# Splitting the loads of T between two issuing engines, from matrix 4 on

## The chip, the cores and the metric

The kernel runs on one core of one Trainium2 chip. The metric is the device time of one execution in microseconds (us). Three timed executions of the kernel before gave 187.58, 187.60 and 187.79 us, median 187.60. Beside them one execution was profiled; all rows come from it.

## What is computed

Each of 16 matrices x[b] (512 x 512, float32) is multiplied from the left by a matrix chosen from a table of 100 by an index, and added to the product:

```python
def _L0_cond_ref(x, fwd_steps, T):
    Tb = T[fwd_steps - 1]
    return jnp.einsum('bij,bjk->bik', Tb, x)
x = x + _L0_cond_ref(x, itok_B_1_98, L0_cond_T)
```

## The kernel before

The sum x + T x is computed as (T + I) x. Work goes matrix by matrix, in two buffers (`SLOTS = 2`): matrix b uses slot b % 2 of x, T, y and of TensorE's accumulators. Float32 precision comes from three products of rounded parts: T and x are each split into a high part (`Tt_hi`, `x_hi`) and a rest (`Tt_lo`, `x_lo`), and TensorE adds hi x hi, hi x lo and lo x hi. That makes 4 row blocks of 12 matmuls, 48 for a matrix, all issued in `product` (line 265).

For a matrix b the engines do this, each in its own program order:

- SyncE (SP) issues every load and store of the loop. `reload(b, s)` (line 213) reads the index (`picked`, line 195), waits until `x_lo` of matrix b - 2 is made (line 217), issues x (1 MB, line 199), waits until T of matrix b - 2 is transposed (line 221), and issues T as four groups of 32 partitions (256 KB each, line 204; a row of a group is 128 floats, so each piece is 512 bytes). Then `store` (line 207) waits for the finished y and issues it (1 MB, line 210).
- GpSimd (POOL) waits for the four groups of T and adds the identity on its diagonal (`add_identity`, line 184). It does nothing else after the start.
- VectorE (DVE), `stage` (line 487), waits for that addition, transposes T in four blocks (line 469), and makes `Tt_lo` (line 484) and `x_lo` (line 477) in between.
- ScalarE (ACT), `stage` (line 412), rounds x of the next matrix to `x_hi` (line 390), rounds T's blocks to `Tt_hi` (line 400) and takes finished blocks out of the accumulators (line 410).
- TensorE (PE), `stage` (line 267), multiplies. In the first row block it reads `x_lo` from the ninth matmul on, and the second half of `x_lo` from the eleventh.

Matrix 0 is loaded in another layout and transposed on TensorE; matrices 1 to 3 are loaded ahead of the loop. The order of the work around the change is written out by hand:

```python
sp.wait_ge(x_lo_ready, (b - 1) * HALVES)
load_x(b, s)
if used_before:
    sp.wait_ge(Tt_ready, (b - 2) * C)
load_T(t, s)
```

Of the kernel before, what the change touches and what calls it, by code (L numbers as in the profile page):

```python
# [34 lines left out]
BLK = 32  # L35
# [3 lines left out]
def cond_resid_kernel(nc: bass.Bass, x: bass.AP, itok: bass.AP, T: bass.AP, out: bass.AP):  # L39
    B, D, _ = x.shape  # L40
    K = T.shape[0]

    C = D // P
# [3 lines left out]
    HALVES = 2  # L47
    HC = C // HALVES
    SLOTS = 2
# [3 lines left out]
    TURNS = (B - SLOTS) // SLOTS  # L53
# [5 lines left out]
    T_cols = T.rearrange("t (a s) (g n) -> t g a s n", a=BLK, g=G)  # L59
# [4 lines left out]

    out_rows = out.rearrange("b (m r) k -> b m r k", r=C)

    def lanes(g):
        return slice(g * BLK, (g + 1) * BLK)

    def halves(half):  # L70
        return slice(half * HC, (half + 1) * HC)

    ctx = ExitStack()
    with ctx:
        def sb(name, shape, dt):
            return ctx.enter_context(nc.sbuf_tensor(name, shape, dt))

        def sem(name):
            return ctx.enter_context(nc.semaphore(name))
# [8 lines left out]
        T_sb = [sb(f"T_sb{s}", [P, D // BLK, C * BLK], F32) for s in range(SLOTS)]  # L88
# [12 lines left out]
        itok_sb = sb("itok_sb", [1, B], itok.dtype)  # L101

        def Tt0_ps(r):
# [2 lines left out]
            bank = acc_ps[0][:, C - 1] if r == 1 else acc_ps[1][:, r - 1]  # L106
            return bank.rearrange("p (c m) -> p c m", c=C)

        def diagonal_of_T0(r):
            return T0_rows[:, r, (C - 1 - r) * P:(C - r) * P]  # L110

# [4 lines left out]
        MOVED, T_MOVED = 16, 16 * G  # L116
        x_loaded = [sem(f"x_loaded{s}") for s in range(SLOTS)]
        T_loaded = [sem(f"T_loaded{s}") for s in range(SLOTS)]
        y_stored = [sem(f"y_stored{s}") for s in range(SLOTS)]

        T0_loaded = [sem(f"T0_loaded{r}") for r in range(C)]
# [2 lines left out]
        itok_loaded = sem("itok_loaded")  # L124
# [6 lines left out]
        Tt_ready = sem("Tt_ready")  # L131
# [7 lines left out]
        x_lo_ready = sem("x_lo_ready")  # L139
# [9 lines left out]
        def own_diagonal(s):  # L149

            whole = T_sb[s][:]
            partitions, (slot, _), column = whole.ap
            return bass.AP(tensor=whole.tensor, offset=whole.offset,
                           ap=[partitions, [D // BLK * column[0], P * BLK // D], [slot + column[0], D // BLK]])
# [3 lines left out]
        @block.gpsimd  # L158
        def _(pool):
            nc.gpsimd.memset(identity[:], 0.0).then_inc(zeroed, 1)  # L160
            pool.wait_ge(zeroed, 1)
            nc.gpsimd.affine_select(out=identity[:], in_=identity[:], compare_op=ALU.not_equal, fill=1.0,
                                    base=0, pattern=[[-1, P]], channel_multiplier=1).then_inc(identity_ready, 1)
            nc.gpsimd.memset(diagonal_mask[:], 0.0).then_inc(mask_built, 1)
            pool.wait_ge(identity_ready, 1)

            for g in range(G):
                pool.wait_ge(mask_built, g + 1)
                nc.gpsimd.affine_select(out=diagonal_mask[:], in_=diagonal_mask[:], compare_op=ALU.not_equal,
                                        fill=1.0, base=-g * (BLK + P * BLK // D),  # L170
                                        pattern=[[-1, P * BLK // D], [0, D // BLK]],
                                        channel_multiplier=1).then_inc(mask_built, 1)

            for r in range(1, C):
                pool.wait_ge(T0_loaded[r], MOVED)
                own = diagonal_of_T0(r)
                nc.gpsimd.tensor_tensor(own, own, identity[:], ALU.add).then_inc(T0_rest_ready, 1)  # L177
            pool.wait_ge(mask_built, G + 1)

            def add_identity(s, loads):  # L180

                pool.wait_ge(T_loaded[s], T_MOVED * loads)
                mask = diagonal_mask[:].rearrange("p (a s) -> p a s", s=D // BLK)
                nc.gpsimd.tensor_tensor(own_diagonal(s), own_diagonal(s), mask, ALU.add).then_inc(T_ready, 1)  # L184

            with pool.Fori(0, TURNS) as turn:
                for s in range(SLOTS):
                    add_identity(1 - s, turn + 1)
            add_identity(1, TURNS + 1)

        @block.sync
        def _(sp):
            def picked(b):

                t = sp.value_load(itok_sb[0:1, bass.ds(b, 1)], min_val=1 - K, max_val=K)  # L195
                return bass.ds((t + (K - 1)) % K, 1)

            def load_x(b, s):
                sp.dma_start(x_sb[s][:], x_rows[bass.ds(b, 1)].rearrange("o p c k -> (o p) c k")
                             ).then_inc(x_loaded[s], 16)  # L200

            def load_T(t, s):
                for g in range(G):
                    sp.dma_start(T_sb[s][lanes(g)], T_cols[t, g].rearrange("o a h n -> (o a) h n")  # L204
                                 ).then_inc(T_loaded[s], 16)

            def store(b, s):

                sp.wait_ge(y_ready, (b + 1) * C)
                sp.dma_start(out_rows[bass.ds(b, 1)].rearrange("o m r k -> (o m) r k"), y_sb[s][:]  # L210
                             ).then_inc(y_stored[s], 16)

            def reload(b, s, used_before=True):

                t = picked(b)
# [9 lines that stand above are left out]
            sp.dma_start(itok_sb[:], itok.rearrange("(a n) -> a n", a=1)).then_inc(itok_loaded, 16)  # L225
            sp.wait_ge(itok_loaded, MOVED)
            t = bass.ds((sp.value_load(itok_sb[0:1, 0:1]) + (K - 1)) % K, 1)  # L227
            for r in range(C):
                sp.dma_start(T0_rows[:, r], T_rows[t, :, C - 1 - r].rearrange("o m j -> (o m) j")  # L229
                             ).then_inc(T0_loaded[r], 16)  # L230
                if r == 0:
                    sp.dma_start(x_sb[0][:, halves(1)], x0_rows[:, halves(1)]).then_inc(x0_right_loaded, 16)  # L232
            load_T(picked(1), 1)
            load_x(1, 1)
            reload(2, 0, used_before=False)
            reload(3, 1)
            sp.wait_ge(y_ready, C)
            sp.dma_start(out0_rows, y_sb[0][:]).then_inc(y_stored[0], 16)
            reload(4, 0)
            store(1, 1)  # L240
            with sp.Fori(1, RELOAD_TURNS) as turn:
                for s in range(SLOTS):
                    b = turn * SLOTS + s
                    reload(b + 3, 1 - s)
                    store(b, s)
            reload(B - 1, 1)
            store(B - 4, 0)
            store(B - 3, 1)
            store(B - 2, 0)

            for r in range(C - 1):
                sp.wait_ge(y_ready, (B - 1) * C + r + 1)
                sp.dma_start(out_rows[B - 1, :, r], y_sb[1][:, r]).then_inc(y_stored[1], 16)
            sp.wait_ge(last_right_ready, 1)
            sp.dma_start(out_rows[B - 1, :, C - 1, RIGHT], y_sb[1][:, C - 1, RIGHT]).then_inc(last_right_stored, 16)

            sp.wait_ge(y_stored[0], MOVED * B // SLOTS)
            sp.wait_ge(y_stored[1], MOVED * (B // SLOTS - 1 + C - 1))
            sp.wait_ge(last_left_stored, MOVED)
            sp.wait_ge(last_right_stored, MOVED)  # L260
# [205 lines left out]
        def _(dve):  # L466
# [41 lines left out]
            dve.wait_ge(identity_ready, 1)  # L508
            dve.wait_ge(T0_loaded[0], MOVED)
            own = diagonal_of_T0(0)  # L510
            nc.vector.tensor_tensor(own, own, identity[:], ALU.add).then_inc(T0_ready, 1)
            rest_of_x0(1).then_inc(x_lo_ready, 1)
# [57 lines left out]
```

## Time and profile before

| | before |
|---|---|
| median of three timed executions | 187.60 us (187.58 to 187.79) |
| the profiled execution | 188.29 us, its span 186.5 us |
| PE busy | 182.1 us, 98% of the span |
| DVE busy | 139.1 us, 75% |
| ACT busy | 101.6 us, 54% |
| POOL busy | 11.9 us, 6% |
| bytes moved | 50.40 MB, mean 270 GB/s |

The profiled execution took 1.79 us more than its span (start and end of the program), and 0.69 us more than the median. A row of the timeline gives start and length in us, engine, line, operation, output and inputs, the number of merged instructions, and in brackets the idle time of the engine before it with what ended it. PE's matmuls overlap, so a row of four that starts 0.23 us after another is one gapless stream.

### The profile page before, as it was taken

To read this page: it belongs to the slowest core of one execution; us is meant where nothing else is said; L and a number is where in the kernel's file an instruction comes from. 1 tells how busy PE (TensorE), PEld (TensorE's weight loads), DVE (VectorE), ACT (ScalarE), POOL (GpSimd) and SP (SyncE) were. 2 spreads that over 40 slices of the span, in tenths; PEclk is the share of its full clock that TensorE was granted. 3 is DMA by queue.
4 is the path that set the end of the run, shared out by engine and by line. 5 is a ranking of instruction groups with operands and counts; after the bars stand their busy time and mean duration, and the time that the engine had idled before them with its cause. 6 is when DMAs were issued, how large, how long until landed. Compare 5 with 4: busy or idle time off the path is not lost.

```text
span 186.5 us, 2703 instructions
## 1 busy us (share of the span) xinstructions
PE 182.1 (98%) x816; PEld 150.4 (81%) x816; DVE 139.1 (75%) x163; ACT 101.6 (54%) x163; POOL 11.9 (6%) x29
## 2 busy tenths in 40 slices
PE   7999999999999999999999999999999999999993
PEld 7677888788888888888888888888888888888883
DVE  0826979996978969596996969797978889695000
ACT  4345648574756555484655557475738464563220
POOL 4111010101001010100001010101001010100000
PEclk9999999999999999999999999999999999999999
DMA  4999999999999999999999999999999999550623
GB/s 158 327 214 386 228 306 226 368 224 377 249 328 308 293 346 248 376 200 365 259 297 306 287 349 242 368 235 364 244 331 289 293 332 215 207 216 0 254 83 113
DMA packets 38231, 50.40 MB, mean 270 GB/s; under 512 B 1618, under 2 KB 32594, under 8 KB 34514
## 3 DMA queue, kind: packets, MB, share of 16 engines
q1 hardware_dynamic: 37810, 49.68, 96.2%
q10 hardware_dynamic: 416, 0.66, 1.1%
q8 instruction: 2, 0.03, 0.1%
q14 instruction: 3, 0.02, 0.1%
HBM read 33.55 MB, written 16.78 MB: 270 GB/s over the span
## 4 chain that ended last, share of the span: by engine, by line
PE 79%; issue 6%; DMA 6%; DVE 4%; SPq 3%; POOL 1%; ACT 0%; POOLq 0%; DVEq 0%
PE acc_ps L265 79%; DMA T_sb<-in_L_cond_T_dram 4%; DVE Tt_sb L469 2%; DMA out_dram<-y_sb 1%; DVE x_lo L477 1%; SPq L204 1%; SPq L229 1%; DMA itok_sb<-in_itok_B_dram 1%; DVE Tt_lo L484 1%; POOL T_sb L184 1%; ACT y_sb L410 0%; SPq L195 0%; SPq L232 0%; SPq L227 0%; DVE y_sb L546 0%
## 5 line engine op out<-in xcount | busy, mean ns | idle before, releaser
L265 PE MATMUL acc_ps<-x_hi,Tt_hi 128*128 128x512 f32 x252 | 93.4, 390 | 0.1
L265 PE MATMUL acc_ps<-x_lo,Tt_hi 128*128 128x512 f32 x252 | 90.9, 390 | 0.1
L469 DVE STREAM_TRANSPOSE Tt_sb<-T_sb 128x512 f32<-128x512 f32 x60 | 66.0, 1124 | 19.8 <-POOL T_sb L184 19.8
L265 PE MATMUL acc_ps<-x_hi,Tt_lo 128*128 128x512 f32 x252 | 70.5, 390 | 0.0
L400 ACT CAST Tt_hi<-Tt_sb 128x512 fp32r<-128x512 f32 x60 | 37.4, 623 | 44.1 <-DVE Tt_sb L469 44.1
L265 PEld LDWEIGHTS acc_ps<-x_hi,Tt_hi 128*128 128x128 f32 x252 | 47.3, 188 | 10.9 <-ACT Tt_hi L395 0.8
L265 PEld LDWEIGHTS acc_ps<-x_lo,Tt_hi 128*128 128x128 f32 x252 | 47.2, 188 | 10.1 <-DVE x_lo L477 0.6
L265 PEld LDWEIGHTS acc_ps<-x_hi,Tt_lo 128*128 128x128 f32 x252 | 47.1, 188 | 9.7
L410 ACT COPY y_sb<-acc_ps 128x512 f32<-128x512 f32 x59 | 34.4, 584 | 25.6 <-PE acc_ps L265 25.6
L484 DVE TENSOR_TENSOR Tt_lo<-Tt_sb,Tt_hi 128x512 fp32r<-128x512 f32 x60 | 40.4, 675 | 4.8 <-ACT Tt_hi L400 3.3
L477 DVE TENSOR_TENSOR x_lo<-x_sb,x_hi 128x1024 fp32r<-128x1024 f32 x30 | 36.7, 1228 | 0.0
L390 ACT CAST x_hi<-x_sb 128x1024 fp32r<-128x1024 f32 x31 | 32.4, 1049 | 1.5 <-DMA x_sb<-in_x_dram 1.5
L184 POOL TENSOR_TENSOR T_sb<-T_sb,diagonal_mask 128x128 f32<-128x128 f32 x15 | 8.0, 530 | 142.5 <-DMA T_sb<-in_L_cond_T_dram 142.5
L546 DVE COPY y_sb<-acc_ps 128x256 f32<-128x256 f32 x1 | 0.4, 425 | 12.0 <-DMA out_dram<-y_sb 12.0
L499 DVE TENSOR_TENSOR x_lo<-x_sb,x_hi 128x512 fp32r<-128x512 f32 x4 | 2.9, 751 | 4.1 <-ACT x_hi L390 4.1
L369 PE MATMUL acc_ps<-idle_operand 128*128 128x128 f32 x20 | 4.6, 429 | 1.0 <-DVE idle_operand L505 1.0
L369 PEld LDWEIGHTS acc_ps<-idle_operand 128*128 128x128 f32 x20 | 4.3, 331 | 1.0 <-DVE idle_operand L505 1.0
L395 ACT CAST Tt_hi<-acc_ps 128x512 fp32r<-128x512 f32 x3 | 1.8, 589 | 5.3 <-PE acc_ps L316 5.3
L484 DVE TENSOR_TENSOR Tt_lo<-acc_ps,Tt_hi 128x512 fp32r<-128x512 f32 x3 | 2.0, 678 | 3.3 <-ACT Tt_hi L395 3.3
L405 ACT COPY y_sb<-acc_ps 128x512 f32<-128x512 f32 x4 | 2.4, 589 | 0.8 <-PE acc_ps L265 0.7
L177 POOL TENSOR_TENSOR T_rows<-T_rows,identity 128x128 f32<-128x128 f32 x3 | 1.8, 586 | 5.6 <-DMA T_rows<-in_L_cond_T_dram 5.5
L316 PEld LDWEIGHTS acc_ps<-identity,T_rows 128*128 128x128 f32 x12 | 1.4, 140 | 0.8 <-POOL T_rows L177 0.6
(27 smaller groups left out, 19.8 us busy)
## 6 DMA issues: line engine op xcount, KB each, us to landing
T_sb<-in_L_cond_T_dram SPq DMA_DIRECT2D x60, 256.0 KB, 7.7
x_sb<-in_x_dram SPq DMA_DIRECT2D x15, 1024.0 KB, 9.1
out_dram<-y_sb SPq DMA_DIRECT2D x15, 1024.0 KB, 10.3
T_rows<-in_L_cond_T_dram SPq DMA_DIRECT2D x4, 256.0 KB, 4.6
out_dram<-y_sb SPq DMA_DIRECT2D x3, 256.0 KB, 2.5
x_sb<-in_x_dram ACTq DMA_DIRECT2D x1, 512.0 KB, 3.3
x_sb<-in_x_dram SPq DMA_DIRECT2D x1, 512.0 KB, 4.2
out_dram<-y_sb ACTq DMA_DIRECT2D x1, 128.0 KB, 1.9
```

Of the source, the lines that this page charges most:

```text
L184: nc.gpsimd.tensor_tensor(own_diagonal(s), own_diagonal(s), mask, ALU.add).then_inc(T_ready, 1)
L204: sp.dma_start(T_sb[s][lanes(g)], T_cols[t, g].rearrange("o a h n -> (o a) h n")).then_inc(T_loaded[s], 16)
L265: return nc.tensor.matmul(acc_ps[s][:, r], T_part[s][:, r, c], x_part[s][:, c], start=first, stop=last)
L369: nc.tensor.matmul(acc_ps[1][:, C - 1, 0:P], idle_operand[:], idle_operand[:], start=True, stop=True)
L390: nc.scalar.copy(x_hi[s][:, cs], x_sb[s][:, cs]).then_inc(x_hi_ready, 1)
L400: nc.scalar.copy(Tt_hi[s][:, r], Tt_sb[:, r]).then_inc(Tt_hi_ready, 1)
L405: nc.scalar.copy(y_sb[0][:, C - 1 - r], acc_ps[0][:, r]).then_inc(y_ready, 1)
L410: nc.scalar.copy(y_sb[s][:, r], acc_ps[s][:, r]).then_inc(y_ready, 1)
L469: nc.vector.transpose(Tt_sb[:, r].rearrange("p c (a h) -> p h c a", a=BLK), T_sb[s][:, r::C].rearrange("p h (n c) -> p h c n", n=BLK)).the ...
L477: nc.vector.tensor_tensor(x_lo[s][:, cs], x_sb[s][:, cs], x_hi[s][:, cs].bitcast(F32), ALU.subtract).then_inc(x_lo_ready, 1)
L484: nc.vector.tensor_tensor(Tt_lo[s][:, r], whole, Tt_hi[s][:, r].bitcast(F32), ALU.subtract).then_inc(Tt_lo_ready, 1)
L499: return nc.vector.tensor_tensor(x_lo[0][:, c], x_sb[0][:, c], x_hi[0][:, c].bitcast(F32), ALU.subtract)
```

## The change

From matrix 4 on, T's four groups are divided. SyncE issues groups 0 and 1 whole and the first 16 partitions of group 2; GpSimd issues group 3 whole and the other 16 partitions of group 2, on its own queue and with a semaphore of their own. SyncE now issues its share of T ahead of x, where x was ahead of T. GpSimd's loop now reads the index, waits for the slot, issues its two DMAs, waits for its share and for SyncE's, and only then adds the identity. Matrices 0 to 3 are loaded as before.

```diff
+        WHOLE, FIRST, SECOND = slice(0, BLK), slice(0, BLK // 2), slice(BLK // 2, BLK)
+        SP_SHARE = ((0, WHOLE), (1, WHOLE), (2, FIRST))
+        OTHER_SHARE = ((3, WHOLE), (2, SECOND))
...
-            def add_identity(s, loads):
-
-                pool.wait_ge(T_loaded[s], T_MOVED * loads)
+            def add_identity(s, moved):
+
+                pool.wait_ge(T_loaded[s], moved)
...
-            with pool.Fori(0, TURNS) as turn:
+            def reload_T(b, s):
+
+                t = pool.value_load(itok_sb[0:1, bass.ds(b, 1)])
+                t = bass.ds((t + (K - 1)) % K, 1)
+                pool.wait_ge(Tt_ready, (b - 2) * C)
+                for g, part in OTHER_SHARE:
+                    nc.gpsimd.dma_start(T_sb[s][lanes(g, part)], T_cols[t, g][:, part].rearrange("o a h n -> (o a) h n")
+                                        ).then_inc(T_share_loaded[s], 16)
+
+            pool.wait_ge(itok_loaded, MOVED)
+            add_identity(1, T_MOVED)
+            add_identity(0, T_MOVED)
+            add_identity(1, T_MOVED * 2)
+            with pool.Fori(1, TURNS) as turn:
                 for s in range(SLOTS):
-                    add_identity(1 - s, turn + 1)
-            add_identity(1, TURNS + 1)
+                    reload_T(turn * SLOTS + 2 + s, s)
+                    pool.wait_ge(T_share_loaded[s], MOVED * len(OTHER_SHARE) * turn)
+                    add_identity(s, turn * (MOVED * len(SP_SHARE)) + T_MOVED * (s + 1))
...
+            def reload_share(b, s):
+
+                t = picked(b)
+                sp.wait_ge(Tt_ready, (b - 2) * C)
+                for g, part in SP_SHARE:
+                    sp.dma_start(T_sb[s][lanes(g, part)], T_cols[t, g][:, part].rearrange("o a h n -> (o a) h n")
+                                 ).then_inc(T_loaded[s], 16)
+
+                sp.wait_ge(x_lo_ready, (b - 1) * HALVES)
+                load_x(b, s)
...
-            reload(4, 0)
+            reload_share(4, 0)
             store(1, 1)
             with sp.Fori(1, RELOAD_TURNS) as turn:
                 for s in range(SLOTS):
                     b = turn * SLOTS + s
-                    reload(b + 3, 1 - s)
+                    reload_share(b + 3, 1 - s)
                     store(b, s)
-            reload(B - 1, 1)
+            reload_share(B - 1, 1)
```

GpSimd's loop before, one turn (two matrices); ISA rows set registers, and what an instruction waits for stands in brackets:

```order
L186 ISA
L184 TENSOR_TENSOR T_sb<-T_sb,diagonal_mask 128x8x16 [waits T_loaded1]
L184 TENSOR_TENSOR T_sb<-T_sb,diagonal_mask 128x8x16 [waits T_loaded0]
L186 REGISTER_ALU
L186 COMPARE_AND_BRANCH
```

GpSimd's loop now, the first half of a turn (one matrix):

```order
L204 ISA
L193 TENSOR_LOAD itok_sb
L195 REGISTER_ALU
L197 ISA [waits Tt_ready]
L197 DMA T_sb<-in_L_cond_T_dram 32x16x128
L197 ISA
L197 DMA T_sb<-in_L_cond_T_dram 16x16x128
L207 REGISTER_ALU
L187 ISA [waits T_share_loaded0]
L189 TENSOR_TENSOR T_sb<-T_sb,diagonal_mask 128x8x16 [waits T_loaded0]
```

The addition for a matrix now stands behind two DMA issues of the same engine, and the issues for the next matrix stand behind this addition. SyncE's loop before, from the waits of one matrix to the first group of T (three more groups follow, then the store):

```order
L217 ISA
L199 ISA [waits x_lo_ready]
L199 DMA x_sb<-in_x_dram 128x2048
L221 ISA
L204 ISA [waits Tt_ready]
L204 DMA T_sb<-in_L_cond_T_dram 32x16x128
```

SyncE's loop now, the same place through the store:

```order
L237 ISA [waits Tt_ready]
L237 DMA T_sb<-in_L_cond_T_dram 32x16x128
L237 ISA
L237 DMA T_sb<-in_L_cond_T_dram 32x16x128
L237 ISA
L237 DMA T_sb<-in_L_cond_T_dram 16x16x128
L240 ISA
L218 ISA [waits x_lo_ready]
L218 DMA x_sb<-in_x_dram 128x2048
L229 ISA [waits y_ready]
L229 DMA out_dram<-y_sb 128x2048
```

SyncE issues five DMAs for a matrix where it issued six, and x has moved behind T.

## Rows read from the trace of the kernel before

**Rows 1.** Page: busy time of the engines; granted clock and DMA share in 40 slices.
```profile
PE 182.1 (98%) x816; PEld 150.4 (81%) x816; DVE 139.1 (75%) x163; ACT 101.6 (54%) x163; POOL 11.9 (6%) x29
...
PEclk9999999999999999999999999999999999999999
DMA  4999999999999999999999999999999999550623
```
**Rows 2.** Groups by line, PE's and ACT's, from 33 to 183 us: xcount | busy us, mean ns | idle before.
```profile
L265 PE MATMUL acc_ps<-x_lo,Tt_hi 128*128 128x512 f32 x218 | 78.5, 390 | 0.1
...
L390 ACT CAST x_hi<-x_sb 128x1024 fp32r<-128x1024 f32 x26 | 27.3, 1049 | 0.0
```
**Rows 3.** Timeline of PE: first four matmuls on x_lo of matrices 2, 4 and 15.
```profile
32.27 1.49 PE L265 MATMUL acc_ps<-x_lo,Tt_hi 128*128 128x512 f32 x4
...
54.50 1.07 PE L265 MATMUL acc_ps<-x_lo,Tt_hi 128*128 128x512 f32 x4
...
174.18 1.07 PE L265 MATMUL acc_ps<-x_lo,Tt_hi 128*128 128x512 f32 x4
```
**Rows 4.** Timeline of POOL: additions for matrices 3, 4, 6 and 15.
```profile
33.80 0.54 POOL L184 TENSOR_TENSOR T_sb<-T_sb,diagonal_mask 128x128 f32<-128x128 f32 x1 [7.45 <-DMA T_sb<-in_L_cond_T_dram]
45.40 0.53 POOL L184 TENSOR_TENSOR T_sb<-T_sb,diagonal_mask 128x128 f32<-128x128 f32 x1 [11.06 <-DMA T_sb<-in_L_cond_T_dram]
...
66.49 0.53 POOL L184 TENSOR_TENSOR T_sb<-T_sb,diagonal_mask 128x128 f32<-128x128 f32 x1 [9.90 <-DMA T_sb<-in_L_cond_T_dram]
...
160.93 0.53 POOL L184 TENSOR_TENSOR T_sb<-T_sb,diagonal_mask 128x128 f32<-128x128 f32 x1 [10.31 <-DMA T_sb<-in_L_cond_T_dram]
```
**Rows 5.** Timeline of DVE: x_lo's second half for matrix 4, last transpose of matrix 5.
```profile
51.24 1.23 DVE L477 TENSOR_TENSOR x_lo<-x_sb,x_hi 128x1024 fp32r<-128x1024 f32 x1
...
63.02 1.14 DVE L469 STREAM_TRANSPOSE Tt_sb<-T_sb 128x512 f32<-128x512 f32 x1
```
**Rows 6.** Timeline of SP's queue: issues for matrix 7, and the store behind them.
```profile
63.31 0.35 SPq L199 DMA_DIRECT2D x_sb<-in_x_dram  x1
64.39 4.50 SPq L204 DMA_DIRECT2D T_sb<-in_L_cond_T_dram  x4
69.07 3.29 SPq L210 DMA_DIRECT2D out_dram<-y_sb  x1
```
**Rows 7.** DMA issues of the page, KB each, median us to landing; then T_sb's and x_sb's landing.
```profile
x_sb<-in_x_dram SPq DMA_DIRECT2D x15, 1024.0 KB, 9.1
...
T_rows<-in_L_cond_T_dram SPq DMA_DIRECT2D x4, 256.0 KB, 4.6
...
L204 SPq DMA_DIRECT2D T_sb<-in_L_cond_T_dram x60: 563/606/3333, 6.1 to 152.1; - x60
...
DMA to landing us min/median/max: 5.4/7.7/11.6
...
DMA to landing us min/median/max: 3.3/9.1/10.2
```
**Rows 8.** The chain of waits: SP reads an index and computes T's address.
```profile
5.21 0.29 SPq L195
...
5.84 0.10 SPq L204
```
**Rows 9.** Windows of 1 us: us, busy of PE, PEld, DVE, ACT, POOL, PEclk, DMA share, GB/s.
```profile
66.00:67.00 1.00, 1.00 (x6) 0.81 (x6) 0.00 (x0) 0.25 (x1) 0.51 (x1) 1.00 1.06 442
...
70.00:71.00 1.00, 1.00 (x6) 0.84 (x5) 1.00 (x2) 1.00 (x3) 0.00 (x0) 1.00 1.17 186
```
**Rows 10.** Groups of DVE by shape, whole span: two kinds of the loop, one of the start.
```profile
L469 DVE STREAM_TRANSPOSE Tt_sb<-T_sb 128x512 f32<-128x512 f32 x60 | 66.0, 1124 | 19.8 <-POOL T_sb L184 19.8
L484 DVE TENSOR_TENSOR Tt_lo<-Tt_sb,Tt_hi 128x512 fp32r<-128x512 f32 x60 | 40.4, 675 | 4.8 <-ACT Tt_hi L400 3.3
...
L516 DVE CAST x_hi<-x_sb 128x512 fp32r<-128x512 f32 x1 | 0.4, 427 | 0.1
```
**Rows 11.** Timeline of the start: ScalarE's table load, the costliest set-up step of an engine.
```profile
1.18 1.28 ACT L390 ACT_TABLE_LOAD   x1 [1.18 <-PEq L559]
```

More of the change, by code:

```diff
@@ L65, in cond_resid_kernel, with lanes @@
     out_rows = out.rearrange("b (m r) k -> b m r k", r=C)
-    def lanes(g):
-        return slice(g * BLK, (g + 1) * BLK)
+    def lanes(g, part=slice(0, BLK)):
+        return slice(g * BLK + part.start, g * BLK + part.stop)
     def halves(half):
@@ L118, in cond_resid_kernel @@
         T_loaded = [sem(f"T_loaded{s}") for s in range(SLOTS)]
+        T_share_loaded = [sem(f"T_share_loaded{s}") for s in range(SLOTS)]
         y_stored = [sem(f"y_stored{s}") for s in range(SLOTS)]
```

## The prediction

> **What bounds the kernel now.** I read the page first. TensorE is busy 98% of the span at a granted clock of 9 tenths or more in every slice [rows 1], 1.00 in the windows [rows 9] (2.4 GHz, the higher of its two levels), and the DMA engines are busy 9 tenths in nearly every slice until the last matrices are loaded [rows 1]. So two resources are near full, and the question is which one the other waits for. The groups by line decide that: from 33 us to 183 us the group of matmuls that reads `x_lo` has 0.1 us of idle time before it in all, and the two other kinds have none [rows 2]. The timeline gives the pace: the first matmul on `x_lo` starts at 54.50 us in matrix 4 and at 174.18 us in matrix 15, so 11 matrices of 48 matmuls take 119.68 us, 10.88 us each and 0.2267 us a matmul, with no gap [rows 3]. **TensorE is the bound from 33 us to the end**; loads only have to keep ahead of it.
>
> How far ahead are they? The critical part of a load is T: GpSimd's addition starts when T's last group has landed, and DVE needs the time from there to the second half of `x_lo`, which TensorE needs at its eleventh matmul. For matrix 4 the addition starts at 45.40 us [rows 4] and `x_lo` is complete at 51.24 + 1.23 = 52.47 us [rows 5]: 7.07 us. TensorE wants it two matmuls after 54.50, at 54.95 us [rows 3]. The addition could thus start as late as 47.88 us: 2.48 us in hand. For matrix 15 the latest start is 119.68 us later, 167.56 us, and the row says 160.93 us: 6.63 us in hand. That matrix 2 shows the one stall (1.49 us for four matmuls that take 1.07 us elsewhere [rows 3]) bears this out: 0.42 us, before anything that the change touches is issued. ScalarE never waited for x after 33 us: its casts of x have 0.0 us of idle time before them [rows 2].
>
> **The change, part by part.**
>
> *SyncE's issues.* Four issues for matrix 7 took 4.50 us, from 64.39 to 68.89 us, the store following at 69.07 [rows 6]. That is 1.13 us a group, 2.8 us for two groups and a half: 1.7 us of issue time less for each matrix. It is worth nothing by itself, as SyncE's issues delay nobody on TensorE's path.
>
> *x behind T.* x of matrix 7 was issued at 63.31 us. Now it waits for the last transpose (63.02 + 1.14 = 64.16 us [rows 5]) and for SyncE's share of T: about 64.4 + 2.8 = 67.2 us, 3.9 us later. At the longest landing seen for x, 10.2 us [rows 7], it is there at 77.4 us. Behind it stand two casts (1.05 us each [rows 2]), a cast and a copy of half that size between them (1.05 us together, an estimate by their size) and one subtraction (1.23 us [rows 5]), 4.4 us, so `x_lo` at about 82 us. TensorE needs it at 54.95 + 3 x 10.88 = 87.6 us. Cost nothing; the cover is 5 us. What is late next, if it were later, is ScalarE's copy of finished blocks, which stands behind the wait for x; its accumulators have a whole matrix to spare.
>
> *T's groups on two queues.* In stretches in which T moves the rate falls to 186 GB/s, against 442 GB/s in one with x and y [rows 9]. Whether two queues at once lift that, no row shows: between no change (T lands as now) and half the time for T. Either way TensorE gains nothing, because it waits for no T: below, the bound on a gain is the 0.1 us of idle time that is left after 33 us.
>
> *GpSimd's new loop.* This is the part that can cost. Before, the addition was all it did. Now its issues for matrix m+1 stand behind the addition for matrix m, which itself waits for the landing of m. The wait for the slot will mostly be over by then: matrix 5's last transpose ends at 64.16 us, matrix 6's addition starts at 66.49 us [rows 4, 5]. So the share is not issued once the slot is free but some 3.5 us later. GpSimd now runs a round: addition 0.53 us [rows 4], index and address (SyncE needs 5.84 - 5.21 = 0.63 us for the same [rows 8]), then w us from its first issue until both pieces have landed. **One round is 1.16 + w, and it must not exceed TensorE's 10.88 us for long.** It starts after matrix 3's addition (33.80 + 0.54 = 34.34 us [rows 4]), so the addition for matrix 4 can start at 34.97 + w, and for matrix 15 at 47.73 + 12 w. With the latest start of 167.56 us this allows **w up to 9.99 us**; each us above costs 12 us, as there are 12 rounds.
>
> No row shows w, for GpSimd issues no DMA here. The nearest rows are T's groups on SyncE's queue: 5.4 us at the least from issue to landing, 7.7 us in the median, 11.6 us at the most, and the same 256 KB with an emptier queue 4.6 us [rows 7]. A second issue behind the first adds 1.13 us at the loop's rate, 3.33 us at the longest issue seen [rows 7]. So w lies between 4.6 + 1.1 = 5.7 us and 11.6 + 3.3 = 14.9 us; at the upper end the cost would be 12 x 4.9 = 59 us, at the lower nothing. The median of SyncE's rows with one more issue gives 8.8 us. I take 7 us, below that, since GpSimd's queue holds nothing else, where T on SyncE's queue stands behind 1 MB of x issued 1.1 us ahead [rows 6]. A round is then 8.2 us and costs nothing.
>
> A page of the Trainium skill prices this: "DMA: Bandwidth & Descriptors", section "Anatomy of one DMA — SWDGE (gpsimd) path", puts a GpSimd DMA at about 2.0 us plus its bytes at 436 GB/s. By it the two pieces would take some 4.9 us one after the other, an estimate, and the sum would be the same.
>
> *Fixed costs.* One queue, two semaphores and a few register steps more at the start: from 0 to 1.28 us, the costliest set-up step of an engine that the trace has [rows 11]. I take 0.1 us or less, as register steps are the nearest (0.10 us in SyncE's row [rows 8]).
>
> **Sum:** 0 on TensorE's path, so the profiled execution stays at its 188.29 us and its span at 186.5. The median of the timed runs was 0.69 us below that execution, and there I forecast **187.6 us, no change**. A difference under 0.2% (0.4 us) can't be told from none here.
>
> **The rivals.**
>
> *GpSimd's round trip is too long (slower).* If building GpSimd's two DMAs takes it several us, or its share moves slowly beside SyncE's queue, w passes 9.99 us and TensorE runs out of T in the late matrices first. At w = 11 us: 12 x 1.01 = 12 us more, about 200 us; at 10.2 us 2.5 us more, about 190. For it: T's groups have taken up to 11.6 us to land. Against it: the median, the queue of its own, and GpSimd's 6% load [rows 1]. Chance 0.13.
>
> *GpSimd kept from issuing by VectorE (slower).* From the end of the addition DVE has work for up to 9.7 us: four transposes and four rests of T [rows 10], two subtractions of x [rows 5]. If its work kept GpSimd from writing what its DMAs need, the share would go out only after that: a round of about 0.53 + 9.7 + 7.7 = 17.9 us. From matrix 4 at 45 us, as now, matrix 15's addition would start at 45 + 11 x 17.9 = 242 us against 167.56: some 74 us more, about 262 us. Against it: such a lock would have to hold for the loop's own operations, transposes of 1124 ns and two-input operations of 675 ns for 512 elements; the one faster copy (427 ns) is in the start [rows 10]. Chance 0.03. The rule stands in the Trainium skill, page "SBUF — State Buffer", section "SBUF: two separate sides": while VectorE runs an operation in a mode that takes two ports, GpSimd can't write descriptors. The row of the copy is the only one here that could be of that kind, and nothing in the loop is.
>
> *A small price (slower).* Set-up at the start, or a first GpSimd DMA that is late once by more than the 12.9 us which matrix 4 allows it (47.88 - 34.97): 0.4 to 2.4 us, 188 to 190 us. Chance 0.12.
>
> *Faster.* T earlier by several us would have to help TensorE. It has 0.1 us to give back after 33 us, and the 0.42 us before that are out of reach; below 187.2 us it needs most of both. Chance 0.06.
>
> *The change moves nothing.* The share is issued late, behind the addition, and T lands when it did before. The time is the forecast's, 187.6 us; I count about a third of its chance to this case.
>
> **How the numbers follow.** No change 0.66, slower 0.13 + 0.03 + 0.12 = 0.28, faster 0.06. The range goes from 187.2 us (all gaps closed) to 190.0 us (the small price in full, or w barely too long). Outside it lie most of the first rival, the second, and a little below: about 0.18.
>
> **What would show it.** Right: TensorE's idle time after 33 us stays near 0.1 us; matrices stay 10.88 us apart; additions of T come no later than 47.88 us for matrix 4 and 167.56 us for matrix 15; GpSimd's rounds stay under 10.88 us with w of 6 to 9 us; x lands within some 14 us of the last transpose. Wrong: matmuls waiting for `x_lo` or `Tt_hi`, with GpSimd's additions a fixed round apart that exceeds 10.88 us; or a later first instruction on all engines. If the time falls by 0.4 us or more, the premise that TensorE waits for nothing is wrong.

## The result, and the profile after

The change is slower: six executions took 194.67 to 202.44 us, median 198.07, against 187.69 (187.47 to 189.04) before; the ratio is 1.037, 95% interval 1.032 to 1.042. Executions of the change differ from each other far more than before's do. The ratio counts those near the fastest; the profile is of the slowest (202.44 us, span 199.9), so sizes read from it are at the upper end.

First the page of the change: busy engines, the chain that ended last by engine (the share of the span that each had in it), TensorE's group on `x_lo` (its idle time and what ended it stand last), and the issues of T with KB and median us to landing.

```profile
PE 185.8 (93%) x816; PEld 149.6 (75%) x816; DVE 138.7 (69%) x163; ACT 101.9 (51%) x163; POOL 27.5 (14%) x54
...
DMA 67%; issue 13%; SPq 6%; DVE 3%; PE 3%; POOLq 3%; POOL 2%; ACT 0%
...
L295 PE MATMUL acc_ps<-x_lo,Tt_hi 128*128 128x512 f32 x252 | 93.1, 394 | 9.3 <-DVE x_lo L507 9.2
...
T_sb<-in_L_cond_T_dram SPq DMA_DIRECT2D x36, 256.0 KB, 5.2
T_sb<-in_L_cond_T_dram POOLq DMA_DIRECT2D x12, 256.0 KB, 8.4
...
T_sb<-in_L_cond_T_dram POOLq DMA_DIRECT2D x12, 128.0 KB, 10.2
```

The same chain in the kernel before:

```profile
PE 79%; issue 6%; DMA 6%; DVE 4%; SPq 3%; POOL 1%; ACT 0%; POOLq 0%; DVEq 0%
```

Where [rows 2] had 0.1 us of idle time before the matmuls on `x_lo`, there are now 9.3 us, nearly all ended by VectorE's `x_lo`, and the chain of waits is made of transfers of T (65% of the span), not of TensorE. TensorE's busy time grew as well, by 3.7 us for the same 816 matmuls; the granted clock is 1.00 over the span in both, and what else filled it stays open. SyncE's groups of T land faster than before (5.2 us against 7.7 [rows 7]); GpSimd's pieces land after 8.4 and 10.2 us, and from the second round on the addition starts 0.1 to 0.2 us after the last one.

The timeline of GpSimd shows the round that the prediction described: addition, two issues, wait, addition.

```profile
44.53 0.52 POOL L189 TENSOR_TENSOR T_sb<-T_sb,diagonal_mask 128x128 f32<-128x128 f32 x1 [7.88 <-DMA T_sb<-in_L_cond_T_dram]
45.78 1.21 POOL L197 DMA_DIRECT2D T_sb<-in_L_cond_T_dram  x2 [0.73 <-issue]
59.12 0.53 POOL L189 TENSOR_TENSOR T_sb<-T_sb,diagonal_mask 128x128 f32<-128x128 f32 x1 [12.13 <-DMA T_sb<-in_L_cond_T_dram]
...
146.10 1.21 POOL L197 DMA_DIRECT2D T_sb<-in_L_cond_T_dram  x2 [0.65 <-issue]
154.63 0.54 POOL L189 TENSOR_TENSOR T_sb<-T_sb,diagonal_mask 128x128 f32<-128x128 f32 x1 [7.33 <-DMA T_sb<-in_L_cond_T_dram]
...
180.78 0.53 POOL L189 TENSOR_TENSOR T_sb<-T_sb,diagonal_mask 128x128 f32<-128x128 f32 x1 [10.20 <-DMA T_sb<-in_L_cond_T_dram]
```

And SyncE's queue in the first of these stretches:

```profile
42.95 2.51 SPq L237 DMA_DIRECT2D T_sb<-in_L_cond_T_dram  x3
45.72 0.59 SPq L218 DMA_DIRECT2D x_sb<-in_x_dram  x1
46.50 0.37 SPq L229 DMA_DIRECT2D out_dram<-y_sb  x1
```

Additions for matrices 4 to 15 run from 44.53 to 180.78 us, 136.25 us for 11 rounds, **12.39 us a round** against TensorE's 10.88. Without the addition (0.53) and about 0.73 to the first issue, w, the time from GpSimd's first issue until the share is there, is 11.1 us. The last addition is 13.2 us later than the latest harmless start, 167.56 us; the span is 13.4 us longer. So the loss is this round and little else. The issues themselves are short, 1.21 us for both. What stands out is their moment: GpSimd's share goes out at 45.78 us, 2.8 us after SyncE's share, just as SyncE issues 1 MB of x (45.72) and the 1 MB store (46.50). This round has the longest w, 13.3 us. In the ten rounds after it the share goes out 0.5 to 4.8 us behind x, and w is 8.5 to 12.9 us; it is shortest where the share is furthest behind x (x at 141.31 us, the share at 146.10, the addition at 154.63), though a share 4.3 us behind x still took 11.4 us.

### The profile page after: what moved, and what is told of

Its sections match the earlier page's. It is cut to its first block, busy times and chain, and to the rows that moved or that the text cites. A ratio compares the mean times of both kernels' runs of the same rounds, so it can differ in the third digit from the quotient of the medians.

```text
span 199.9 us, 2788 instructions
## 1 busy us (share of the span) xinstructions
PE 185.8 (93%) x816; PEld 149.6 (75%) x816; DVE 138.7 (69%) x163; ACT 101.9 (51%) x163; POOL 27.5 (14%) x54
## 2 busy tenths in 40 slices
DMA packets 30359, 50.40 MB, mean 252 GB/s; under 512 B 1810, under 2 KB 23570, under 8 KB 26642
## 4 chain that ended last, share of the span: by engine, by line
DMA 67%; issue 13%; SPq 6%; DVE 3%; PE 3%; POOLq 3%; POOL 2%; ACT 0%
DMA T_sb<-in_L_cond_T_dram 65%; SPq L223 4%; PE acc_ps L295 3%; POOL T_sb L189 2%; DVE Tt_sb L499 2%; DMA out_dram<-y_sb 1%; POOLq L193 1%; DVE x_lo L507 1%; POOLq L197 1%; SPq L259 1%; DMA itok_sb<-in_itok_B_dram 1%; DVE Tt_lo L514 1%; SPq L218 1%; SPq L214 0%; POOL T_sb L197 0%
## 5 line engine op out<-in xcount | busy, mean ns | idle before, releaser
L295 PE MATMUL acc_ps<-x_lo,Tt_hi 128*128 128x512 f32 x252 | 93.1, 394 | 9.3 <-DVE x_lo L507 9.2
L295 PEld LDWEIGHTS acc_ps<-x_lo,Tt_hi 128*128 128x128 f32 x252 | 46.6, 188 | 22.1 <-DVE x_lo L507 13.0
L514 DVE TENSOR_TENSOR Tt_lo<-Tt_sb,Tt_hi 128x512 fp32r<-128x512 f32 x60 | 39.9, 665 | 3.3 <-ACT Tt_hi L430 1.3
L197 POOL DMA_DIRECT2D T_sb<-in_L_cond_T_dram x24 | 14.6, 615 | 9.1 <-issue 9.1
## 6 DMA issues: line engine op xcount, KB each, us to landing
out_dram<-y_sb SPq DMA_DIRECT2D x15, 1024.0 KB, 12.9
T_sb<-in_L_cond_T_dram POOLq DMA_DIRECT2D x12, 128.0 KB, 10.2
```

Of the source, the lines that this page charges most:

```text
L197: nc.gpsimd.dma_start(T_sb[s][lanes(g, part)], T_cols[t, g][:, part].rearrange("o a h n -> (o a) h n")).then_inc(T_share_loaded[s], 16)
L295: return nc.tensor.matmul(acc_ps[s][:, r], T_part[s][:, r, c], x_part[s][:, c], start=first, stop=last)
L514: nc.vector.tensor_tensor(Tt_lo[s][:, r], whole, Tt_hi[s][:, r].bitcast(F32), ALU.subtract).then_inc(Tt_lo_ready, 1)
```

## The experiments

The theory: GpSimd's issue for a matrix stands behind the landing of the one before; one round has to fit one matrix, and w is too long for that. The rivals are named in the expectations. Where an interval is given, it is of the ratio to the kernel before on the same chip; the other medians, of four executions each, stand without one.

**Issue the share before the addition.** The issue no longer stands behind the addition; the last turn is written out behind the loop:

```diff
+            reload_T(4, 0)
-            with pool.Fori(1, TURNS) as turn:
+            with pool.Fori(1, TURNS - 1) as turn:
...
-                    reload_T(turn * SLOTS + 2 + s, s)
+                    reload_T(turn * SLOTS + 3 + s, 1 - s)
                     pool.wait_ge(T_share_loaded[s], MOVED * len(OTHER_SHARE) * turn)
                     add_identity(s, turn * (MOVED * len(SP_SHARE)) + T_MOVED * (s + 1))
+            last = TURNS - 1
+            reload_T(B - 1, 1)
...
```

> GpSimd issues its share of T for matrix m+1 before it adds the identity for matrix m, so the issue waits for the slot alone. Theory (a round of addition, index, issue and landing on GpSimd is the bound, 0.53 + 0.7 + 11.1 = 12.4 us): two shares are in flight, the round no longer closes over one matrix; additions come at TensorE's pace, 10.9 us apart, TensorE is gapless after 33 us, 187.5 to 188.5 us, though a share still takes 9 to 12 us to land. Rival 1 (x behind T is what costs): still 194 to 198 us. Rival 2 (two queues at once slow all transfers, so that T as a whole comes too late wherever it is issued): additions more than 11 us apart, over 191 us.

Measured: 188.75 us, ratio 1.001 (0.996 to 1.007): the loss is gone. (The median is a little above the bounds named; the kernel before, beside it, took 188.48.) Its timeline of GpSimd:

```profile
43.73 1.20 POOL L197 DMA_DIRECT2D T_sb<-in_L_cond_T_dram  x2 [6.98 <-DVE Tt_sb L505]
44.95 0.54 POOL L189 TENSOR_TENSOR T_sb<-T_sb,diagonal_mask 128x128 f32<-128x128 f32 x1
54.57 1.20 POOL L197 DMA_DIRECT2D T_sb<-in_L_cond_T_dram  x2 [9.09 <-DVE Tt_sb L505]
56.43 0.53 POOL L189 TENSOR_TENSOR T_sb<-T_sb,diagonal_mask 128x128 f32<-128x128 f32 x1 [0.65 <-DMA T_sb<-in_L_cond_T_dram]
```

The issues now wait for the slot (DVE's transposes), and the addition hardly waits. The share issued at 43.73 us is ahead of x, and the pieces land in 7.0 us in the median, 8.0 at the most (9.1 and 12.5 in the change), earlier than the 9 to 12 us expected. So two things changed at once: the round is open, and the share lands sooner. That the open round would also bear a landing as long as the change's is argued, not shown; from the second round on the addition comes 11.3 us or more after the first issue of its own share, about the change's w. Rivals 1 and 2 of the expectation fall: x is still behind T, and both queues are still in use.

**The order alone.** SyncE issues all of T, ahead of x; GpSimd nothing:

```diff
+            def reload_T_first(b, s):
+
+                t = picked(b)
+                sp.wait_ge(Tt_ready, (b - 2) * C)
+                load_T(t, s)
+
+                sp.wait_ge(x_lo_ready, (b - 1) * HALVES)
+                load_x(b, s)
...
-                    reload(b + 3, 1 - s)
+                    reload_T_first(b + 3, 1 - s)
```

> SyncE issues all four groups of T, but ahead of x, as in the change; GpSimd issues nothing. Theory: no cost, 187.4 to 188.0 us, x lands some 4 us later than before and ScalarE may wait for it, TensorE does not. Rival 1 (the order costs): 190 us or more.

Measured: 188.84 us, ratio 1.000 (0.996 to 1.005). No cost, though the median is above the bounds named: the kernel before, beside it, took 188.48. The addition for matrix 15 comes at 155.62 us, 5.3 us earlier than before [rows 4]: T is further ahead, and TensorE gains nothing from it.

**x ahead again.** The change with the other order on SyncE:

```diff
+                sp.wait_ge(x_lo_ready, (b - 1) * HALVES)
+                load_x(b, s)
                 sp.wait_ge(Tt_ready, (b - 2) * C)
...
-                sp.wait_ge(x_lo_ready, (b - 1) * HALVES)
-                load_x(b, s)
```

> The change, but SyncE issues x ahead of its share of T as before. Theory: the round on GpSimd is untouched, 12 us or so, 193 to 200 us. Rival 1 (the order costs): 187.5 to 188.5 us. Rival 3 (GpSimd's pieces land late because x and the store are issued just when they are, so that another order frees them): w well under 10 us and 187.5 to 189 us.

Measured: 195.07 us in the median (189.78 to 196.50). Additions go from 46.59 to 174.09 us, 11.59 us a round, and the pieces land in 8.8 us. Most of the loss is there with x ahead, so the order is not its cause; whether the somewhat shorter round comes from the order, this run does not show. From the second round on SyncE issues x 3.4 to 8.0 us ahead of GpSimd's share here, and the pieces still land late: x at the very moment of the share is not needed for a long w.

**The same dependence without GpSimd's queue.** SyncE issues the share, once the addition for the matrix before is done:

```diff
-                    reload_T(turn * SLOTS + 2 + s, s)
...
                 load_x(b, s)
+                sp.wait_ge(T_ready, b - 1)
+                for g, part in OTHER_SHARE:
+                    sp.dma_start(T_sb[s][lanes(g, part)], T_cols[t, g][:, part].rearrange("o a h n -> (o a) h n")
+                                 ).then_inc(T_share_loaded[s], 16)
```

> GpSimd issues no DMA; SyncE issues all of T, but group 3 and half of group 2 only once the addition for the matrix before is done, behind x on its queue. Theory (the dependence of one matrix's issue on the landing of the one before is the cause, whichever engine issues): additions come 0.5 + some 0.2 + 1.7 for the issues + 8 to 10 for the landing, 10.5 to 12.5 us apart, slower than before: 190 to 202 us. Rival (GpSimd's queue, with descriptors built in software, is the cause): no loss, 187.5 to 188.8 us.

Measured: 214.58 us in the median (192.62 to 217.76), three of the four executions slower than any of the change. GpSimd's additions and SyncE's queue in the profile:

```profile
46.67 0.53 POOL L189 TENSOR_TENSOR T_sb<-T_sb,diagonal_mask 128x128 f32<-128x128 f32 x1 [13.24 <-DMA T_sb<-in_L_cond_T_dram]
60.45 0.53 POOL L189 TENSOR_TENSOR T_sb<-T_sb,diagonal_mask 128x128 f32<-128x128 f32 x1 [13.25 <-DMA T_sb<-in_L_cond_T_dram]
...
190.58 0.53 POOL L189 TENSOR_TENSOR T_sb<-T_sb,diagonal_mask 128x128 f32<-128x128 f32 x1 [11.04 <-DMA T_sb<-in_L_cond_T_dram]
```
```profile
45.38 0.67 SPq L207 DMA_DIRECT2D x_sb<-in_x_dram  x1
47.37 1.65 SPq L233 DMA_DIRECT2D T_sb<-in_L_cond_T_dram  x2
```

(190.58 - 46.67) / 11 = 13.1 us a round. With no DMA on GpSimd the round is longer still, since the late pieces now stand behind x on one queue. So the dependence costs without GpSimd's queue too, and the queue of its own makes it milder. The expectation's 190 to 202 us was too low.

**A smaller share.** GpSimd issues half of group 2 alone:

```diff
-        SP_SHARE = ((0, WHOLE), (1, WHOLE), (2, FIRST))
-        OTHER_SHARE = ((3, WHOLE), (2, SECOND))
+        SP_SHARE = ((0, WHOLE), (1, WHOLE), (3, WHOLE), (2, FIRST))
+        OTHER_SHARE = ((2, SECOND),)
```

> The change with a smaller share for GpSimd: half of group 2 only, 128 KB in one DMA; SyncE issues groups 0, 1, 3 and the other half of 2. Theory with w set by bytes (384 KB in 11.1 us): w of 5 to 7 us, the round 6.5 to 8.5 us, 187.5 to 188.5 us. Theory with w set by waiting behind x and the store on the same engines whatever the size: w of 9 to 11 us, 187.5 to 195 us.

Measured: 191.81 us in the median (187.78 to 192.80). The piece lands in 7.6 us in the median, 8.9 at the most: a third of the bytes takes most of the time, so w is not set by bytes alone, nor is it as long as the second theory had it. Another wait took over, as the waits of this kernel show:

```profile
ACT x_hi L420 <- DMA x_sb<-in_x_dram: 37.1, 13, 3.8
```

ScalarE now waits for x 13 times, 37.1 us in all (once, 1.5 us, before): x, behind four issues of T, lands after 10.9 us in the median, and x makes up 23% of the chain that ended last, T 5%. The additions do not wait for GpSimd here but for SyncE's last piece of T: in the round from 46.38 us GpSimd's piece is there 8.5 us after its issue, at 54.8 us, SyncE's last piece at 57.2 us, and the addition starts at 57.24 us. So in this run another wait than w sets the time.

**What makes w long.** First the stores of matrices 1 to 14 are cut to 64 KB, so that most of that output is left out:

```diff
-                sp.dma_start(out_rows[bass.ds(b, 1)].rearrange("o m r k -> (o m) r k"), y_sb[s][:]
+                sp.dma_start(out_rows[bass.ds(b, 1)].rearrange("o m r k -> (o m) r k")[:, 0:1, 0:128], y_sb[s][:, 0:1, 0:128]
```

> The change with stores of matrices 1 to 14 cut to 64 KB each (128 of 2048 elements in each of 128 partitions); the rest of their output is left out. Theory that w is long because the share moves beside the 1 MB store and the 1 MB of x issued at the same moment: landing of GpSimd's pieces falls from 9.1 us in the median to 5 to 7 us, rounds of 7.5 to 9 us fit, 186.5 to 188.5 us. Rival (w is long by itself, or by x alone): landing still 8.5 us or more, 192 to 198 us.

Measured: 189.69 us, ratio 1.010 (1.007 to 1.013); landing 8.2 us in the median, rounds of (165.90 - 43.64) / 11 = 11.1 us. Most of the loss goes (the change's ratio was 1.037), though the landing falls by 0.9 us only: between the two expectations. In the mean of all rounds but the first, w is 9.8 us against the change's 11.1, just below the 9.99 us that the prediction allowed. Then x of matrices 4 to 15 is cut to 64 KB as well, and then x alone (the rest of x is not loaded, so the products leave it out):

```diff
-                load_x(b, s)
+                sp.dma_start(x_sb[s][:, 0:1, 0:128], x_rows[bass.ds(b, 1)].rearrange("o p c k -> (o p) c k")[:, 0:1, 0:128]
+                             ).then_inc(x_loaded[s], 16)
```

> As e6 (stores of matrices 1 to 14 cut to 64 KB), and x of matrices 4 to 15 cut to 64 KB of its 1 MB as well; the rest of x is not loaded, so only T and little else moves. Theory that w is long through sharing the engines with x and the store: GpSimd's pieces land in 4 to 6 us (a group of 256 KB took 4.4 us in the start, with little beside it), rounds of 6.5 to 8.5 us fit, 186 to 188.5 us. Rival (GpSimd's pieces take 8 us or so by themselves): landing 7.5 us or more, additions 10 us or more apart where TensorE does not hold them back.

> The change with x of matrices 4 to 15 cut to 64 KB each; the stores are whole. Theory (x, issued at the same moment as GpSimd's share, takes more of w than the store, which cost 0.9 us of it): landing 5.5 to 7.5 us, rounds under 10.9 us, 186.5 to 188.5 us. If both matter the same: 8 us as with small stores.

Measured: with both cut 188.01 us, ratio 0.998 (0.994 to 1.003), landing 5.7 us in the median; with x alone cut 188.24 us, ratio 0.997 (0.992 to 1.001), landing 5.8 us, 7.2 at the most. GpSimd's timeline of the latter:

```profile
44.93 1.20 POOL L197 DMA_DIRECT2D T_sb<-in_L_cond_T_dram  x2
53.21 0.59 POOL L189 TENSOR_TENSOR T_sb<-T_sb,diagonal_mask 128x128 f32<-128x128 f32 x1 [7.08 <-DMA T_sb<-in_L_cond_T_dram]
54.66 1.20 POOL L197 DMA_DIRECT2D T_sb<-in_L_cond_T_dram  x2 [0.86 <-issue]
62.44 0.53 POOL L189 TENSOR_TENSOR T_sb<-T_sb,diagonal_mask 128x128 f32<-128x128 f32 x1 [6.58 <-DMA T_sb<-in_L_cond_T_dram]
```

Here w is 62.44 - 54.66 = 7.8 us (7.3 to 8.3 us in all rounds), a round 9.2 us, and the dependence that is still there costs nothing. GpSimd's pieces land no later than SyncE's (4.2 and 6.0 us against 5.8 and 6.6 in the medians of the page), so its queue is not slow by itself; in most rounds the last to land is SyncE's piece, and GpSimd's share is there up to 1.4 us before the addition. So **the 1 MB of x that moves beside the share makes up the difference between a w of 7 to 8 us and one of 11**. The store takes less of w, 1.3 us, though cutting it leaves more bytes out: 36.63 MB are moved then and 38.60 MB with x cut, against 50.40 MB. So it is not the total alone that counts; and with w so near its threshold, those 1.3 us were most of the loss.

**A delay in the round.** A memset on GpSimd between addition and issue:

```diff
+                    nc.gpsimd.memset(scratch[:], 0.0).then_inc(scratched, 1)
+                    pool.wait_ge(scratched, (turn - 1) * SLOTS + s + 1)
                     reload_T(turn * SLOTS + 2 + s, s)
```

> The change with a memset of 1024 elements a partition on GpSimd, and a wait for it, between the addition and the next issues (some 0.7 to 1.2 us, from the 0.20 us of one of 128 elements). Theory (the round is the bound): each of the 12 rounds grows by it, 8 to 14 us more than the change, 203 to 212 us. Rival 2 (the DMA engines' rate is the bound, the round only follows): the delay is absorbed, 194 to 200 us as the change.

> The same delay in the kernel that issues the share before the addition (e1). Theory: no longer in a round that binds; 187.5 to 189.5 us, as e1. If even there it costs 5 us or more, the round over two matrices is short of time too.

> As e7 with a memset three times as long (some 2.8 us instead of 0.96). Theory (the round is the bound and a landing has a floor below which a later issue can't push it): 12 x 1.9 = 23 us above e7 if none of it is made up for by faster landing, at least half of it: 215 to 228 us. Rival (a later issue goes on being made up for by faster landing, as most of the first us was): 203 to 212 us.

Measured: with 0.96 us in the round 203.58 us in the median (199.20 to 205.10), 5.5 us above the change's median on another chip, less than the 8 to 14 forecast, and a difference between medians whose executions overlap; with the same memset in the kernel that issues early 187.98 us, ratio 0.998 (0.995 to 1.002), nothing. With 2.68 us in the round 203.92 us (202.02 to 206.61), no more than with 0.96 and far below the 215 to 228 forecast: here the rival is right. The timeline of that kernel says why:

```profile
61.37 2.68 POOL L207 MEMSET scratch<- 128x3072 f32 x1
65.42 1.21 POOL L198 DMA_DIRECT2D T_sb<-in_L_cond_T_dram  x2 [1.37 <-issue]
71.90 0.53 POOL L190 TENSOR_TENSOR T_sb<-T_sb,diagonal_mask 128x128 f32<-128x128 f32 x1 [5.28 <-DMA T_sb<-in_L_cond_T_dram]
```

The pieces land in 6.0 us in the median (8.1 with the short delay, 9.1 in the change), w is here 71.90 - 65.42 = 6.5 us (7.4 us in the mean of all rounds but the first; 9.8 with the short delay), and the round (180.24 - 48.45) / 11 = 12.0 us, against 12.5 with the short delay and 12.4 in the change. From the second round on the share goes out 4.5 to 7.9 us behind x, in the change at most 4.8 us. A share issued later meets less of what SyncE issued ahead of it, and its landing gives back what the delay took; whether x, the store or SyncE's own share of T counts most there, this run does not separate.

No version beat the kernel before; the two early-issue kernels and the order alone equal it.

## Why the prediction was wrong

*TensorE is the bound and has a few us in hand.* Held. Whatever kept T in time (issue early, order alone, small x) gave before's time, and T 5.3 us earlier gave nothing.

*x behind T costs nothing.* Held in the change, whose chain of waits is T, and for the order by itself. With four issues of T on SyncE and one on GpSimd it did not: there x became the wait, so the 5 us of cover that the prediction counted do not carry over to another division of T.

*One round on GpSimd is 1.16 + w and must not exceed 10.88 us.* Held: the threshold, the place (additions later each matrix, TensorE waiting for `x_lo`) and the size, though the rounds were not of one length (9.7 to 14.6 us). With a round of 12.39 us the last addition missed its latest start by 13.2 us, and the span grew by 13.4.

*w is 7 us.* **This is the step that failed.** The prediction had a row that gave 8.8 us and bounds up to 14.9, and went below the row because "GpSimd's queue holds nothing else". w measured 11.1 us in the profiled execution; from the fastest one, 194.67 us, the prediction's own sum gives (194.67 - 187.6) / 12 + 9.99 = 10.6 us, an estimate. The row's 8.8 us would have stayed below the 9.99 us allowed too. The same text had put x's issue at 67.2 us and GpSimd's at about 67.6 (64.16 + 3.5), within half a us, and did not put the two side by side: a queue of its own did not spare the share the 1 MB of x beside it. With x cut, w was 7.8 us, close to the value taken.

The Trainium skill, page "DMA: Bandwidth & Descriptors", section "Issuing engines are not separate DMA queues", says that DMAs run on the same 16 engines and interleave whichever engine started them. The runs agree: GpSimd's pieces land in 9.1 us beside x and in 5.8 us without it. The estimate of 4.9 us for w, from the fit on the same page of the Trainium skill, section "Anatomy of one DMA — SWDGE (gpsimd) path", stood below every w read here: the shortest was 5.9 us, with x cut (share issued at 105.73 us, its last piece landed at 111.61).

*12 us for each us of w.* Right as arithmetic, but w is no constant: a delay of 2.68 us cost no more than one of 0.96. The round stayed near 12 us, as a later share landed faster.

*The rivals.* The first rival, given 0.13, is what happened, for its second reason: the share moved slowly beside SyncE's queue. Its own price, about 200 us at a w of 11, was near the 202.44 us of the execution in which w was read. The chance followed from the w taken, and was too small. VectorE did not keep GpSimd from issuing: both issues take 1.2 us in every kernel with two of them in the loop (1.4 us the first time), while VectorE works: in the change those at 45.78 us run beside two transposes from 45.08 to 47.19 us. The range ended at 190 us because the rival was left outside.

## What to carry to other kernels

Before an engine that waits for a transfer is also made to issue the next one, write down its loop as a round (wait, work, issue, landing) and compare it with the pace of the bound; if it doesn't fit, issue ahead of the wait, which here cost one changed index and a last turn written out. Take the landing time from what moves at the moment of the issue, on all queues, and not from how empty the issuing queue is; with a threshold of 10 us and a nearest row of 8.8 us, the case that crosses it deserves more than a small chance.

## What the runs showed of the hardware that was not expected

The half group of 128 KB, issued second, landed later after its own issue than the 256 KB group ahead of it: 10.2 us against 8.4 in the change, 6.0 against 4.2 with x cut. Which of its place and its 16 partitions does that was not separated; issued alone, in the run with the smaller share, the same half group landed after 7.6 us. Issuing cost GpSimd 0.61 us a DMA in the median of the change, little more than SyncE's 0.57 for its own share of T.
